# Linear attention: the Pool engine adds the two channel halves ahead of three channel sums

## The diff under test

For the layer norm of blocks 1 to 3 Pool adds the halves of x, and the halves of the squared deviations; for all four blocks it adds the halves of the squared outputs. The PE then makes one product where it made two. Block 0 keeps both products for mean and variance. The Pool's values copies are split in two, so that the sum of squares stands between them.

```diff
+            x_sum = sba("x_sum", [P, BLK])
+            s_xsum = sema("xsum"); s_sqs = sema("sqs"); s_oss = sema("oss")
...
-                def padded_values(i):
-                    for u in range(2):
+                def padded_values(i, us):
+                    for u in us:
...
+                def summed_rows(b):
+                    if b > 1:
+                        pool.wait_ge(s_mean, b)
+                    pool.tensor_tensor(x_sum[:], x_t[:, 0, b * BLK:(b + 1) * BLK], x_t[:, 1, b * BLK:(b + 1) * BLK], ALU.add).then_inc(s_xsum, 1)
+
+                def summed_squares(b):
+                    pool.wait_ge(s_sq, b + 1)
+                    pool.tensor_tensor(sq[:, 0, :], sq[:, 0, :], sq[:, 1, :], ALU.add).then_inc(s_sqs, 1)
+
+                def summed_out_squares(i):
+                    pool.wait_ge(s_osq, i + 1)
+                    pool.tensor_tensor(sq[:, 0, :], sq[:, 0, :], sq[:, 1, :], ALU.add).then_inc(s_oss, 1)
+
...
                 rotated_keys(0)
+                pool.wait_ge(ld_x, 16)
+                summed_rows(1)
                 for i in range(NB):
-                    padded_values(i)
+                    if i > 0:
+                        summed_out_squares(i - 1)
+                    padded_values(i, [0])
+                    if i + 1 < NB:
+                        summed_squares(i + 1)
+                    padded_values(i, [1])
+                    if i + 2 < NB:
+                        summed_rows(i + 2)
                     if i + 1 < NB:
                         rotated_keys(i + 1)
+                summed_out_squares(NB - 1)
...
                 def mean(b):
-                    for k in range(KD):
-                        mm = pe.matmul(psum[:, 7, :], mean_w, x_t[:, k, b * BLK:(b + 1) * BLK], start=k == 0, stop=k == KD - 1)
+                    if b == 0:
+                        for k in range(KD):
+                            mm = pe.matmul(psum[:, 7, :], mean_w, x_t[:, k, 0:BLK], start=k == 0, stop=k == KD - 1)
+                    else:
+                        pe.wait_ge(s_xsum, b)
+                        mm = pe.matmul(psum[:, 7, :], mean_w, x_sum[:], start=True, stop=True)
                     mm.then_inc(s_mean, 1)
 
                 def variance(b):
-                    pe.wait_ge(s_sq, b + 1)
-                    for k in range(KD):
-                        mm = pe.matmul(psum[:, 7, :], mean_w, sq[:, k, :], start=k == 0, stop=k == KD - 1)
+                    if b == 0:
+                        pe.wait_ge(s_sq, 1)
+                        for k in range(KD):
+                            mm = pe.matmul(psum[:, 7, :], mean_w, sq[:, k, :], start=k == 0, stop=k == KD - 1)
+                    else:
+                        pe.wait_ge(s_sqs, b)
+                        mm = pe.matmul(psum[:, 7, :], mean_w, sq[:, 0, :], start=True, stop=True)
                     mm.then_inc(s_var, 1)
...
                 def out_norm(i):
-                    pe.wait_ge(s_osq, i + 1)
+                    pe.wait_ge(s_oss, i + 1)
                     pe.wait_ge(s_std, NC * i + NC)
-                    for k in range(KD):
-                        mm = pe.matmul(psum[:, 0, :], mean_w, sq[:, k, :], start=k == 0, stop=k == KD - 1)
-                    mm.then_inc(s_ss, 1)
+                    pe.matmul(psum[:, 0, :], mean_w, sq[:, 0, :], start=True, stop=True).then_inc(s_ss, 1)
```

## The computation

```python
x = x + _L0_attn_ref(_layernorm(x, axis=-1), ...)

def _layernorm(x, axis=-1, eps=1e-05):
    m = jnp.mean(x, axis=axis, keepdims=True)
    v = jnp.var(x, axis=axis, keepdims=True)
    return (x - m) / jnp.sqrt(v + eps)

def _L0_attn_ref(x, Wq, Wk, Wv, Wo, Wg1, Wg2, norm_w):
    ...   # silu queries, cumulative log-sum-exp keys, rotation, chunked scan -> o
    gate = jax.nn.sigmoid(x @ Wg1 @ Wg2)
    o = o * gate
    o = o * jax.lax.rsqrt(jnp.mean(o * o, axis=-1, keepdims=True) + EPS) * norm_w
    return o @ Wo
```

## Where the time went without the edit

| | |
|---|---|
| Median of three runs | 1497.74 us |
| Profiled execution, its own time | 1495.92 us |
| Span of the profiled execution | 1494.2 us |
| Linear attention, to its barrier | about 225 us of the span |
| PE busy over the span | 1305.2 us (87%) |
| DVE, ACT, Pool busy | 473.4, 684.9, 395.4 us |

### One profiled run, no edit

The page is one execution under the profiler, slowest core; times in us unless marked ns, Lnnn a source line. Parts: engine busy times, 40 slices in busy tenths (PEclk is TensorE's granted clock), DMA queues, the critical chain, the costliest instruction groups (busy, mean ns, idle before and its releaser), DMA issues.

```text
span 1494.2 us, 29623 instructions
## 1 busy us (share of the span) xinstructions
PE 1305.2 (87%) x10944; PEld 856.3 (57%) x10944; DVE 473.4 (32%) x832; ACT 684.9 (46%) x1232; POOL 395.4 (26%) x385
## 2 busy tenths in 40 slices
PE   6899985851999999999997358999999999999995
PEld 2555652330333343343342247988899889998995
DVE  4677766650131242242243401111111111111111
ACT  2455331311998888888884012322233233332331
POOL 3122207000000114114114433333333333343341
PEclk9999997985999999999998569999999999999998
DMA  5000000277100010010004038265742452336223
GB/s 212 2 1 1 1 2 21 97 107 99 39 23 13 20 43 13 19 45 13 2 30 170 31 140 255 58 180 145 232 118 35 128 167 35 75 108 183 56 35 74
DMA packets 46542, 113.03 MB, mean 76 GB/s; under 512 B 9120, under 2 KB 32112, under 8 KB 39136
## 3 DMA queue, kind: packets, MB, share of 16 engines
q1 hardware_dynamic: 28096, 86.94, 19.0%
q0 software_dynamic: 18368, 24.98, 8.7%
HBM read 204.45 MB, written 23.00 MB: 152 GB/s over the span
## 4 chain that ended last, share of the span: by engine, by line
PE 54%; DMA 6%; ACT 6%; issue 5%; SPq 1%; POOL 1%; DVE 1%; POOLq 0%; ACTq 0%; DVEq 0%
PE psum L1616 17%; PE psum L1624 15%; PE psum L1478 9%; PE psum L1467 9%; DMA arena<-in_f_w_dram 6%; ACT pr L1193 5%; PE psum L1492 1%; PE psum L1607 1%; POOL slot_rows L1131 1%; PE psum L1535 1%; PE psum L1509 1%; PE psum L1498 0%; PE psum L1504 0%; SPq L1065 0%; SPq L1068 0%
## 5 line engine op out<-in xcount | busy, mean ns | idle before, releaser
L1193 ACT ACTIVATE pr<-psum 128x1024 f32<-128x1024 f32 (+1 forms) x416 | 385.4, 1064 | 92.9 <-PE psum L1467 88.4
L1209 ACT ACTIVATE q_room<-psum,arena 128x128 f32<-128x128 f32 x632 | 180.2, 368 | 451.5 <-PE psum L1616 451.5
L1616 PE MATMUL psum<-q_room,arena 128*128 128x128 f32 x2528 | 301.1, 278 | 19.8 <-DMA arena<-in_f_w_dram 18.5
L1616 PEld LDWEIGHTS psum<-q_room,arena 128*128 128x128 f32 x2528 | 296.4, 194 | 31.9 <-DMA arena<-in_f_w_dram 20.0
L1624 PE MATMUL psum<-arena,q_room 128*128 128x256 f32 x1264 | 285.7, 379 | 0.0
L1467 PE MATMUL psum<-q_room,arena 97*32 97x512 bf16 (+1 forms) x3264 | 226.8, 385 | 44.2 <-DMA q_room<-shifts 39.5
L1624 PEld LDWEIGHTS psum<-arena,q_room 128*128 128x128 f32 x1264 | 234.1, 190 | 28.6
L1478 PE MATMUL psum<-pr,v_pad 128*32 128x512 f32 (+1 forms) x1664 | 226.9, 608 | 3.2 <-ACT pr L1193 2.5
L1467 PEld LDWEIGHTS psum<-q_room,arena 97*32 97x32 bf16 (+1 forms) x3264 | 95.7, 97 | 209.5 <-issue 161.6
L1151 POOL DMA_INDIRECT y_rows<-q_room,idx x79 | 126.3, 1598 | 326.4 <-DVE q_room L1435 222.7
L1426 DVE COPY q_room<-psum 128x256 f32<-128x256 f32 x79 | 33.5, 424 | 266.0 <-PE psum L1607 259.2
(11 more groups left out here) (215 smaller groups left out, 1082.5 us busy)
## 6 DMA issues: line engine op xcount, KB each, us to landing
arena<-in_f_w_dram SPq DMA_DIRECT2D x81, 1028.0 KB
arena<-in_f_w_dram SPq DMA_DIRECT2D x81, 1024.0 KB
q_room<-q_parts SPq DMA_DIRECT2D x96, 64.0 KB
arena<-k_parts SPq DMA_DIRECT2D x6, 800.5 KB, 28.5
q_parts<-qp SPq DMA_DIRECT2D x12, 256.0 KB, 2.4
k_parts<-kp SPq DMA_DIRECT2D x12, 208.0 KB, 2.2
y_rows<-ctx_t POOLq DMA_DIRECT2D x4, 512.0 KB, 3.3
xn_rows<-ctx_t POOLq DMA_DIRECT2D x4, 512.0 KB, 3.3
```

The lines of the kernel that those rows point to most:

```text
L1193: act.activation(pr[0:rows, n % 3, 2 * e:2 * e + 2, :], psum[0:rows, b:b + 2, :], ACT.Exp).then_inc(s_ex, 1)
L1209: act.activation(hid[:, a, f, :], psum[:, 2 * a + b, (f % 4) * P:(f % 4 + 1) * P], ACT.Gelu, bias=w1[:, a, KD * F + f:KD * F + f + 1]).the ...
L1616: mm = pe.matmul(psum[:, 2 * a + b, (f % 4) * P:(f % 4 + 1) * P], w1[:, a, k * F + f * P:k * F + (f + 1) * P], xgt[:, a, k, :], start=k == ...
```

## Expected

In the head of a block the gapless PE was taken to bound, with DVE, then ACT, waiting for the mean. 1.72 + 1.72 + 0.86 - 0.4 = 3.9 us off 1497.74, about half a microsecond back: 1494.2 us, range 1490.5 to 1498.0.

## Measured

The edit hardly moved the run time (+0.37%).

The changed kernel took 1503.12 us (median of 22 runs, 1497.44 to 1509.02), the kernel before 1497.45 us (22 runs, 1489.90 to 1506.65). The ratio is 1.0037 with a 95% interval of 1.0021 to 1.0053: slower by about 5.7 us.

The account below looks back on a forecast made before the run.

Parts of the forecast that it names:

- the zero for the first block: First block: the addition lengthens the PE's wait for the squares, ACT's own queue hides it, so gain and loss are 0.
- about half a microsecond: Whole kernel: about half a microsecond of the gain may go back through a lower PE clock after the longer waits.
- The slower side that I named: Variance, three blocks: longer PE gaps lower the clock several microseconds, queries feed ACT late, about 1500 us; slower given 0.04.
- The gain of the later blocks: Second and third block: centring, squares and queries begin 1.72 us sooner, gaining 1.72 each; fourth block gains 0.86.
- 0.86 are left in the fourth: Fourth block: only the mean square has one product fewer, a gain of 0.86 us.
- where 0.4 was forecast: Variance: squares end just as the two queries do, so the 1.27 us addition leaves the PE waiting some 0.4 us.
- a loss of 0.4 us: End, mean square as a bare chain: 1.27 us more for the addition, 0.86 less for the product, 0.4 lost.

## Review

### Why the prediction was wrong

The forecast was 1494.2 us, 3.5 us or 0.2% faster, with a range up to 1498.0. Measured was 1503.12 against 1497.45 us: slower by 0.37% (interval 0.21 to 0.53%). Below, a block's time runs from its value rows to those of the next block, and the end is the stretch from the last squares to the barrier.

**The main cause is the PE's granted clock, in two places where Pool's addition makes the PE wait.** In the first block the PE waited 3.92 us for the added squares instead of 0.98, fell to half clock (granted 0.50 from 45 to 51 us), and needed 3.62 us for four query instructions that take 1.88. At the end it waited 2.98 us instead of 1.63, and then one product took as long as two had (2.08 against 1.98 us), and the output product 6.16 us instead of 5.40. The first block went from 50.48 to 54.06 us and the end from 12.20 to 14.40. With products that nobody reads put into these two waits, so that the PE stayed at work and all else was kept, the first block took 51.35, the end 11.00, and the kernel 1496.07 us. With these two places alone changed the kernel took 1503.57 us, and with these two alone left as before, 1496.36. The granted clock of whole executions goes the same way in the medians: 0.938 for the changed kernel (22 runs) and 0.9395 with the two places alone changed (10), but 0.943 before (31), and 0.942 both with these places left as before and with the waits filled (10 each).

**The step that failed is the zero for the first block.** I had reasoned that the addition lengthens the wait for the squares there, that ACT's own queue hides this, and that the clock takes back about half a microsecond in all. The wait grew by 2.94 us, not by 1.27, since three parts of the change add up: the squares become ready 1.3 us later by the addition; the queries ahead are through 1.15 us earlier, mostly by the shorter mean; and the centring comes 0.44 us later because the scans are slowed. The last is what was left out of the sum, the first two were there to be added. And ACT's queue did not hide it: even with the wait filled and the instructions behind it at full speed (1.13 and 1.88 us) the block lost 0.87 us. The other 2.7 us are the slow instructions, 0.95 on the variance's product and 1.74 on the query quarter. With 1.7 us at the end (below) the clock cost 4.4 us in the traces, where the forecast gave it half a microsecond. A gap of 2.23 us ahead of the scores, followed by instructions of nearly twice the length (four 128x128 products took 1.11 us instead of 0.66), stood in the trace of before as a hint. The slower side that I named was this mechanism, but with too small a chance, and put in all three blocks: in the second and third the wait is 1.16 us and the clock stays full.

**The gain of the later blocks was a third of the forecast.** The step was that the shorter products ahead of the centring start it, the squares and the queries sooner by what they save, 1.72 us in the second and third block, and that 0.86 are left in the fourth. Measured were 0.48, 0.49 and 0.54. That the PE gets through sooner is right: in the third block the queries begin 1.42 us sooner. But the centring begins only 0.56 us sooner, because the addition of the output squares falls beside DVE's scans: it took 2.09 us instead of 1.26, and four scans 5.78 instead of 4.81. So the normalisation of the outputs and the centring behind the scans waited for DVE and no longer for the PE. With this addition taken out and the two others kept, the scans took 4.81 us, and the second and third block gained 0.76 and 0.77 us, more than with it. The Trainium skill, "SBUF — State Buffer", section "Who interferes with whom", states that "A DVE instruction with two SBUF inputs contends with a GpSimd instruction that reads SBUF". The scan reads two arrays from SBUF and the addition reads two, and the trace agrees: 0.97 us more for the scans, 0.83 for the addition. The wait in front of the variance came to 1.16 us in the third block where 0.4 was forecast: in the trace of before the squares end 0.9 us ahead of the two query quarters (137.06 against 137.97), not just as they do, and after the change this lead was 0.24 us.

**The end was mis-sized by the clock.** Forecast was a loss of 0.4 us: an addition more, a product less. At full clock it would be that, 0.48: the product starts 1.34 us later behind the squares, and two instructions take 1.12 us, as they did in the run with the additions in these two places alone, instead of 1.98 for four. The other 1.7 us of the 2.20 are the low clock, 0.96 on the product and 0.76 on the output. These are differences of single traces, and the end varies by itself: with its old code it took 12.20, 11.99 and 10.51 us in three traces, with the addition 14.40 and 13.55 in two.

**The sum.** 3.58 + 2.20 - 1.51 = 4.3 us by the stretches, beside 5.7 us by the medians with an interval of 3.1 to 7.9. The rest of the kernel, behind the barrier, is untouched and took between 1268.8 and 1272.5 us in six traces, a spread that is wider than the difference of the two figures. Without the added low clock the sum would be 0.87 + 0.48 - 1.51, nearly nothing (an estimate from these traces): even then the change would not have shown the forecast gain.

What stays open is how often an execution pays in the first block. Three traces with the 3.92 us wait and nothing in it show 54.06, 54.09 and 50.73 us, beside 50.48 and 50.74 without the longer wait. The 50.73 comes from the kernel with the mean square back to two products, which took 1500.87 us in the median of ten; the traced execution had the highest granted clock of the ten, 0.945 against a median of 0.9395, so most of them seem to have paid more.

### What to carry to other kernels

Taking work from a busy PE by putting another engine's operation on the chain ahead of it pays only where that chain has slack; where it has none, work out the whole new gap on the PE (later input plus earlier readiness) and charge what follows it at half clock if the trace shows such drops after gaps of that size. Before moving an addition to Pool, look at what DVE does in the same microseconds: a two-input operation on each can lengthen both, as here by 0.97 and 0.83 us. The first and the last round of a loop lack the work that hides such a wait in the middle ones (3.92 and 2.98 us here, beside 1.16), so price them by themselves.

### What the runs showed of the hardware

A few products without a use, seven in all, put into two waits took 7.05 us off the median of the changed kernel, where 3 to 5 were expected. The output product behind them came down from 6.16 to 3.70 us. Part of that may be chance: with the old code at the end it took 5.40, 5.18 and 3.70 us in three traces, each after the same wait of 2.70 us.

Pool's one-input copies and its two-input additions behave differently beside DVE's scans. Four copies took 4.72 us beside scans and 1.96 us away from them, yet in the kernel before the change, with copies beside them, four scans took 4.81 us, and a two-input addition stretched them to 5.78. Why the scans give way to the one and not to the other is not shown.

The low clock does not fall at the same place in every execution of the same code: behind a wait of 2.98 us at the end, one run had it on the product (2.08 us) and another only behind it (1.12 us).
